# Second attention of a transformer layer: three of four output-bank copies of a block on VectorE instead of ScalarE

## What was changed

ScalarE's copies of groups 0, 1 and 2, which stood after the exponentials of steps 2, 4 and 6, are gone. VectorE makes them in steps 3, 5 and 7, ahead of that step's maxima and behind the other work of the step before and of that step. Group 3 stays on ScalarE, in step 0 of the next block (in the last block, at its end).

```diff
--- before.py
+++ after.py
@@ -1535,8 +1535,6 @@
                     act_exp(act, b, n, 1)
                     if is_block(b, 0) and n == 0:
                         prev["act_tail"](act)
-                    if n and n % SEQS == 0:
-                        act_out(act, b, n // SEQS - 1)
                     if before and n == 0:
                         act_out(act, b.after(-1), GROUPS - 1)
                     if n == MAX1_AT:
@@ -1609,6 +1607,12 @@
                 nc.vector.tensor_tensor(mx[half][:, :, 1, :, :].rearrange("p s j g -> p g s j"),
                                         part[:, :, :, :, 1], part[:, :, :, :, 2], ALU.max).then_inc(s_mx, 1)
 
+            def dve_out(dve, b, g):
+                dve.wait_ge(s_pv, STEPS * b.t + SEQS * (g + 1))
+                if g == 0:
+                    wait(dve, s_os, 16 * b.t)
+                nc.vector.tensor_copy(o_sb[:, g, :], o_bank[:, :]).then_inc(s_oc, 1)
+
             def dve_inverse(dve, b):
 
                 dve.wait_ge(s_ol, 32 * (b.t + 1))
@@ -1634,6 +1638,8 @@
                         dve_v(dve, n1)
                     if one and before and n == OUT_AT + 1:
                         dve_down(dve, b.after(-1))
+                    if n > 1 and n % SEQS:
+                        dve_out(dve, b, n // SEQS - 1)
                     if one:
                         dve_first(dve, n1, n)
                     if is_block(b, 0) and n == 0:
```

## The computation

```python
def _L0_attn_b_ref(encodings, attn_w, attn_b, out_w, out_b):   # HIDDEN 128, HEADS 16, HEAD 8, 256 tokens
    ...
    q, k, v = jnp.split(qkv, 3, axis=-1)
    mask = jnp.arange(n)[:, None] <= jnp.arange(n)[None, :]
    scores = jnp.einsum('bhki,bhqi->bhkq', k, q) / math.sqrt(HEAD)
    scores = jnp.where(mask, scores, NEG_INF)
    probs = jax.nn.softmax(scores, axis=2)
    combined = jnp.einsum('bhkq,bhkl->bhql', probs, v)
    out = combined.transpose(0, 2, 1, 3).reshape(b, n, HIDDEN)
    return out @ out_w.T + out_b

x = x + attn_a(layernorm(x)); x = x + ffn(layernorm(x))
x = x + attn_b(layernorm(x)); x = x + ffn(layernorm(x))        # x: 16 sequences, 256 tokens, 128 features
```

## Baseline

| | us |
|---|---|
| time, median of 3 runs | 736.01 (726.88 to 736.6) |
| the profiled execution's own time | 731.12 |
| its span in the profile | 729.4 |
| busy: TensorE / VectorE / ScalarE / GpSimd | 665.8 / 497.1 / 451.8 / 425.8 |

### Its profile

How to read it: one execution, slowest core, us unless ns; L and a number is a source line. 1 busy time by engine, 2 the same in 40 slices (tenths; PEclk the granted TensorE clock), 3 DMA queues, 4 the chain that set the end, 5 groups by cost and what they waited for, 6 DMA issues and landing times.

```text
span 729.4 us, 13978 instructions
## 1 busy us (share of the span) xinstructions
PE 665.8 (91%) x4716; PEld 467.1 (64%) x4716; DVE 497.1 (68%) x958; ACT 451.8 (62%) x801; POOL 425.8 (58%) x443
## 2 busy tenths in 40 slices
PE   3889997799999999998999999998988999999997
PEld 1455654478777776675555655655546777877785
DVE  6769998577656688456867867865668667776521
ACT  2668887456666666445666666665675566566664
POOL 4545543277877777434444554543565777777773
PEclk9989999999999999999999999999999999999999
DMA  6101230000000001730645754745122000000000
GB/s 191 40 21 41 57 37 1 1 1 1 1 0 0 1 0 45 245 116 29 229 144 184 260 165 169 249 148 182 38 69 92 0 15 15 14 0 15 16 14 30
DMA packets 33028, 52.47 MB, mean 72 GB/s; under 512 B 4560, under 2 KB 9680, under 8 KB 32976
## 3 DMA queue, kind: packets, MB, share of 16 engines
q1 hardware_dynamic: 32784, 51.53, 22.4%
q10 hardware_dynamic: 192, 0.26, 0.1%
HBM read 27.15 MB, written 24.38 MB: 71 GB/s over the span
## 4 chain that ended last, share of the span: by engine, by line
PE 57%; DVE 18%; issue 8%; ACT 7%; DMA 6%; POOL 2%; SPq 1%; DVEq 1%; ACTq 0%; POOLq 0%
PE banks L220 54%; DVE b_segment_max L1599 3%; ACT b_prob L1504 3%; DVE xn L182 3%; DMA b_o_dram<-b_o 3%; DVE a_mx L652 2%; DMA f_h_lo<-b_k_dram 1%; ACT a_prob L553 1%; DMA b_den<-b_o_dram 1%; DVE f_gate L1088 1%; DVE f_h_hi L1091 1%; PE banks L212 1%; PE banks L977 1%; DVE f_hidden L1094 1%; DVE a_prob L666 1%
## 5 line engine op out<-in xcount | busy, mean ns | idle before, releaser
L1158 POOL TENSOR_TENSOR f_g_lo<-f_gelu,f_g_hi 128x512 fp32r<-128x512 f32 x127 | 162.9, 1292 | 53.5 <-ACT f_g_hi L1044 53.0
L1043 ACT ACTIVATE f_gelu<-banks,cols 128x512 f32<-128x512 f32 x128 | 88.3, 690 | 130.6 <-PE banks L220 108.7
L1709 POOL TENSOR_SCALAR_AFFINE_SELECT b_prob<-b_prob 128x512 f32<-128x512 f32 x128 | 81.5, 638 | 107.0 <-ACT b_prob L1504 106.5
L1599 DVE TENSOR_REDUCE b_segment_max<-banks 128x6 f32<-128x768 f32 x128 | 116.1, 949 | 33.4 <-PE banks L220 33.2
L1504 ACT ACTIVATE b_prob<-banks 128x768 f32<-128x768 f32 x128 | 102.3, 806 | 55.7 <-PE banks L220 55.7
L220 PE MATMUL banks<-f_g_hi,whi 128*128 128x512 f32 x320 | 130.4, 408 | 1.9 <-POOL f_g_lo L1158 1.4
L220 PE MATMUL banks<-f_g_lo,whi 128*128 128x512 f32 x320 | 126.7, 396 | 0.0
L1151 POOL TENSOR_TENSOR f_h_lo<-f_hidden,f_h_hi 128x512 fp32r<-128x512 f32 x60 | 77.6, 1293 | 62.8 <-DVE f_hidden L1094 61.1
L220 PE MATMUL banks<-f_h_hi,whi 128*128 128x512 f32 x256 | 104.3, 407 | 6.1 <-POOL f_h_lo L1151 3.3
L220 PE MATMUL banks<-f_h_lo,whi 128*128 128x512 f32 x256 | 101.5, 396 | 0.0
L1044 ACT ACTIVATE f_g_hi<-banks,cols 128x512 fp32r<-128x512 f32 x128 | 87.4, 682 | 0.0
(11 more groups left out here) (125 smaller groups left out, 1061.0 us busy)
## 6 DMA issues: line engine op xcount, KB each, us to landing
f_h_hi<-b_q_dram SPq DMA_DIRECT2D x16, 512.0 KB, 4.0
f_h_lo<-b_k_dram SPq DMA_DIRECT2D x16, 512.0 KB, 5.0
b_o_dram<-b_o SPq DMA_DIRECT2D x8, 1024.0 KB, 4.3
b_q_dram<-b_q_hi SPq DMA_DIRECT2D x16, 256.0 KB, 3.3
b_k_dram<-b_k_hi SPq DMA_DIRECT2D x16, 256.0 KB, 3.6
w_stage<-in_wF SPq DMA_DIRECT2D x8, 352.0 KB, 3.2
b_q_dram<-b_q_lo SPq DMA_DIRECT2D x8, 256.0 KB, 3.4
b_k_dram<-b_k_lo SPq DMA_DIRECT2D x8, 256.0 KB, 3.7
```

What stands on the lines that cost most here:

```text
L1043: nc.scalar.activation(gf[c % 2][:, :], z_bank[c % 2], ACT.Gelu, scale=scale).then_inc(s_gf, 1)
L1158: nc.gpsimd.tensor_tensor(lo[:, c, :], gf[c % 2][:, :], hi[:, c, :].bitcast(F32), ALU.subtract).then_inc(s_glo[c % 2], 1)
L1599: nc.vector.reduce_max(seg[:, g, s, 2 * p:2 * p + 2, :], first_pass[:, 2 * p:2 * p + 2, 0:3 * P].rearrange("p b (c k) -> p b c k", c=3), A ...
L1709: nc.gpsimd.affine_select(out=pr, in_=pr, compare_op=ALU.is_ge, fill=0.0, base=0, pattern=[[0, 4], [1, P]], channel_multiplier=-1).then_in ...
```

## Forecast, written ahead of the run

The prediction took no engine as full, the second attention being bound by a chain of waits over ScalarE, TensorE and VectorE. Its block terms added about 20 us, less 3 for slack, giving 753 us, between 742 and 764.

## Measured

New time over old: 1.032, so slower.

The changed kernel takes 756.96 us (median of 4 runs, 751.29 to 759.91). The ratio to the kernel before is 1.032, with a 95% interval of 1.0275 to 1.0366: it is slower. The profiled execution took 751.29 us, with a span of 749.5 us against 729.4.

A forecast was written before the change was run, and what follows sets the result against it.

The forecast's parts named there:

- Taking the copies from ScalarE gains almost nothing: Second attention: a 0.60 us ScalarE copy falls into a gap, as ScalarE then still waits 0.84 us for TensorE.
- The premise that no engine is full: Second attention: a chain of waits runs from ScalarE's exponentials over TensorE to VectorE's maxima and back.
- A VectorE copy costs 0.69 us: VectorE operations on 128x512 take 0.65 to 0.69 us; 0.69 was used for the copy.
- Ordinary blocks: Five blocks at 1.8 us each, 9 us (step 3 1.5, steps 5 and 7 0.3 together); the seventh block about 2.
- The first block: First block of the second attention, without a reciprocal: 0.7 us longer.
- The last block: Copies wait behind the reciprocal or the feed-forward gate: 10.4 us, of which 8 was taken for overlap.
- Group 0: Last block, first copy: waits behind the reciprocal, ending at 537.6 against 533.00, 4.6 us.
- Group 1: Last block, second copy: behind the feed-forward gate, 542.2 against 538.72, 3.5 us, less 0.60 for ScalarE's earlier tanh.
- Group 2: Last block, third copy, in step 7: taken to be like group 1's, put at 2.9 us.
- The 3 us taken off for slack: Taken off the sum of about 20 us over all blocks, for slack behind step 3.

## Looking back

### Why the prediction was right, and which of its terms were mis-sized

The prediction was 753 us within 742 to 764, slower because VectorE's copies would stand behind instructions that wait. The kernel took 756.96 us, 1.032 of before (1.0275 to 1.0366).

**The main cause is the place of the copies in VectorE's list.** TensorE may not write the next group into the output bank before the copy, and VectorE works in order. With all 24 copies kept on VectorE, but put ahead of the feed-forward gate and of the reciprocal, the kernel took 733.77 us, 0.996 of before (0.9923 to 0.9997), and the waits of TensorE's matmuls for the copies fell from 18.9 to 0.8 us. The load is not the cause, for VectorE was just as busy in that kernel (132.16 us over six blocks, against 130.96). The Trainium skill, "Trainium Architecture — The Big Picture", section "What this means for kernel authors", says that a matmul does not block a copy on VectorE unless a semaphore is put between them. The trace agrees from the other side: the matmuls that need the copy's semaphore waited 3.42 to 4.43 us for it in the last block.

**Taking the copies from ScalarE gains almost nothing: right.** The prediction read this from the 0.84 us that ScalarE waited for TensorE behind a copy of 0.60 us. In the changed kernel that same exponential waits 1.43 us: the time of the copy turned into more waiting. With 14.3 us of copies gone from ScalarE (24 of 0.597) and TensorE hardly held up by those on VectorE, the kernel gained 0.4% (0.03 to 0.77%). The premise that no engine is full fits ScalarE and VectorE (105.0 and 121.8 us busy of the 165.4 us of the six blocks before the change) better than TensorE (150.9 us).

**A VectorE copy costs 0.69 us: right.** The trace has 0.68 us (median 680 ns).

**Ordinary blocks: right in mechanism, too dear.** These are the six blocks between the first and the last. The prediction had 1.5 us for the copy behind the reciprocal, in step 3, and 0.3 us for those of steps 5 and 7. In the block read, the values of group 1 came 1.26 us later. The trace names six waits of values matmuls for a copy in the six blocks, all in step 3, 7.1 us together. A later copy can still hold up the maxima behind it; the chain that ended last runs over one in step 7, at 413.39 us.

The six blocks grew by 7.1 us, where the terms said 11. The first four of them ran at a granted clock of 1.00 in both kernels and grew by 3.7 us (113.4 against 109.7), 0.9 us each where 1.8 was put. With the copies put ahead these four took 109.9 us, so the place of the copies is the whole of that loss. The other two grew by 3.4 us, with a clock of 0.91 against 0.97. With the copies put ahead they still took 2.3 us more than before (58.0 against 55.7), at 0.91 as well, though no values matmul waited for a copy there. Whether the change has a part in that clock is not shown: the kernel before has executions at a lower clock too (0.967 to 0.991 over whole executions).

The first block grew by 0.7 us, the number that was forecast, but 0.3 us of that was there before its first copy on VectorE.

**The last block: the step that was mis-sized.** The prediction worked out 10.4 us and took 8, "since some will overlap". The block grew by 12.4 us, from 20.7 to 33.1. With only this block's copies back on ScalarE it took 19.5 us and the kernel 742.38 us. In the kernel before, ScalarE's copy of group 0, the tanh behind it and the last instruction of the gate stood so:

```profile
532.35 0.60 ACT L1512 ACTIVATE b_o<-banks 128x512 f32<-128x512 f32 x1 [1.77 <-DMA b_o_dram<-b_o]
...
532.84 0.68 ACT L1035 ACTIVATE f_tanh<-banks,f_scales 128x512 f32<-128x512 f32 x1
...
535.79 0.69 DVE L1100 TENSOR_TENSOR f_h_lo<-f_hidden,f_h_hi 128x512 fp32r<-128x512 f32 x1
```

- Group 0 was put at 4.6 us and cost 3.2 (from the first ScalarE copy of the block to the values of group 1: 6.90 us before, 10.14 after). The prediction left the reciprocal at its time in the kernel before, 536.40 us. It had no wait of its own there; it stood behind the gate, and the gate behind a tanh that ScalarE made only after its own copy had waited 1.77 us for a store. Without that copy the tanh came 1.4 us earlier, counted from the same point (5.33 against 6.74 us).
- Group 1 was put at 2.9 us and cost 3.8 (from its values to those of group 2: 5.72 us before, 9.50 after). The 0.60 us that the tanh was to gain did not come, as it took 5.20 us from the values matmuls to that tanh, against 4.90 before. With filler matmuls put ahead of the values this stretch ran at a granted clock of 1.00, not 0.67, and took 3.75 us. So about 1.45 us of the 3.8 is the clock, and 2.3 us the order.
- Group 2 was put at 2.9 us and cost 5.5 (5.07 to 10.57 us). From the values matmuls to the tanh it took 5.26 us at a clock of 0.68, so by the same 3.75 us about 1.5 us is the clock. Another 1.0 us is the last instruction of the gate, a subtraction, which took 1.70 us instead of 0.69 while GpSimd's normalisation ran. It did so in the kernel before (1.71 us), but there no copy stood behind it.

With the fillers the way from the values of group 3 to the store was shorter by 0.8 us too (2.73 against 3.51). An estimate from these three differences puts the clock at 3.7 us of the 12.4. That is most of the 4.4 us that the term of 8 lacked: the chain of waits was about right, and the clock behind the waits was put at nothing.

The number is in part luck. The ordinary blocks were put 3.9 us too high and the last block 4.4 us too low, and the two errors nearly cancel: the terms add up to 19.7 us, and the span grew by 20.1. The 3 us taken off for slack then left the forecast some 4 us low and inside its range.

**The clock was not in the prediction at all.** The granted clock of TensorE in the last block, in pieces of 5 us (windows view of the changed kernel, columns as in the windows above):

```profile
534.50:539.50 5.00, 4.95 (x59) 3.09 (x57) 1.85 (x9) 4.16 (x7) 2.84 (x5) 1.00 0.57 213
539.50:544.50 5.00, 1.06 (x18) 0.41 (x16) 3.88 (x6) 1.80 (x3) 2.82 (x4) 1.00 0.24 65
544.50:549.50 5.00, 5.00 (x50) 2.35 (x42) 0.00 (x0) 1.78 (x3) 1.27 (x2) 0.66 0.20 56
549.50:554.50 5.00, 1.58 (x30) 0.71 (x26) 3.39 (x5) 1.81 (x3) 1.27 (x2) 1.00 0.00 0
554.50:559.50 5.00, 5.00 (x40) 2.36 (x40) 0.00 (x0) 2.22 (x4) 1.27 (x2) 0.66 0.00 0
559.50:564.50 5.00, 0.57 (x5) 0.17 (x8) 4.85 (x6) 1.38 (x2) 4.10 (x4) 0.73 0.00 0
564.50:569.50 5.00, 5.00 (x44) 3.42 (x36) 0.92 (x4) 1.25 (x2) 0.07 (x1) 0.59 0.19 75
```

TensorE is busy for 1.06 us of the second piece, and in the next one the granted clock is 0.66: from 546.4 to 548.0 us it is 0.50, the lower of the engine's two levels (1.2 of 2.4 GHz). The same comes behind the two other waits. So each of these waits for a copy is paid a second time, by slower matmuls right behind it: 16 values matmuls took 1.50 us there instead of 0.86. With filler matmuls in those waits the clock of the block rose from 0.81 to 0.91 and the block fell from 33.1 to 30.8 us. The Trainium skill, "TensorE: Matmul & The Clock Gate", section "Part 1: The HAM clock gate", says that TensorE's clock is set by how busy the engine has been recently; the pieces above agree.

### What to carry to other kernels

When an instruction that frees a buffer moves to another engine, read what will stand ahead of it in that engine's list, above all what waits for a DMA or for another engine, and not how busy that engine is: the same 24 copies cost 3.2% behind such waits and nothing ahead of them. Look at the blocks with other contents one by one, since here three copies of the last block cost two thirds of the whole. Where the new wait leaves TensorE idle for some microseconds (3.4 to 4.4 here), expect the matmuls behind it to run at a lower clock as well.

### What the runs showed that was not expected

- In the last block TensorE's granted clock fell to 0.81 with waits of 3.4 to 4.4 us, and filler matmuls won back 2.3 of 33.1 us.
- A VectorE subtraction of 128x512 took 1.70 us instead of 0.69 where a GpSimd product of 1.26 us began 0.10 us ahead of it (561.64 and 561.74 us in the changed kernel), and 1.71 us at the same place in the kernel before.
- The last block took 19.6 us, not 20.7, with all copies on VectorE in the better place, but 19.5 us with its copies on ScalarE and only the others on VectorE. So the engine of its copies is not the reason. In the kernel before, the copy of group 0 had waited 1.77 us for a store, with the tanh behind it; with its copies on ScalarE in the changed kernel that wait was 0.55 us.
